# Two graph tiles shown and searched in halves, and attention scores handed from engine to engine in two parts

## The chip, the core and the metric

The kernel runs as one program on one core of a Trainium2 chip. The metric is the device time of one execution in microseconds (us), as the median of several executions. The engines of the core are named as in the profile: PE (TensorE, the matmuls, with PEld for the loading of their weights), DVE (VectorE), ACT (ScalarE), POOL (GpSimd) and SP (SyncE, which here only starts DMAs).

## The reference, cut to what matters

The input is x of 2048 rows by 128 and an adjacency matrix of 2048 by 2048. Four blocks follow each other, each added to x.

```python
# 1. graph attention, 4 heads of 32
e = src[:, :, None] + dst.T[None, :, :]
e = jnp.where(e > 0, e, ALPHA * e)
e = jnp.where(mask, e, NEG_INF)
attn = jax.nn.softmax(e, axis=-1)
out = jnp.einsum('nhm,mhd->nhd', attn, h)
# 2. product-key memory: each token and each of 8 heads picks 16 rows of a table,
#    their weighted sums are the keys and values of a causal attention
k = jnp.einsum('bnhk,bnhkd->bnhd', kv_scores, keys_table[ind])
v = jnp.einsum('bnhk,bnhkd->bnhd', kv_scores, values_table[ind])
sim = jnp.einsum('bihd,bjhd->bhij', q, k)
attn = jax.nn.softmax(jnp.where(causal, sim, neg), axis=-1)
out = jnp.einsum('bhij,bjhd->bhid', attn, v)
# 3. a second graph block: softmax of adj * (x @ H_v) over each row, times x
# 4. 32 small experts, one for each token
```

## The kernel before

The 2048 rows are 16 tiles of 128. A plan (`plan_steps`) lists items, and each engine goes through that one list in its own program order. Engines meet only at semaphores.

- **graph** items compute the graph attention of tiles 0 and 1, all four heads in one go. Tile 0 runs alone, before any table row can be asked for; tile 1 runs while the rows of tile 0 are gathered.
- **step** items follow, four to a tile n. A step holds up to three things side by side: one graph head of a later tile (`m`), the choice of table rows for two of the eight memory heads of tile n+1 (`p`), and the attention of two heads of tile n against all earlier tiles (`q`, n blocks of 128 columns). The steps with q = 13 are the last ones with a graph head, those with q = 14 have only a choice beside the attention, those with q = 15 the attention alone.
- **end** and **own** items close a tile; `own` is the attention of a tile to itself.

POOL gathers the table rows: 2048 indirect DMAs (L733), 128 for each tile, into a ring of four slots with four DMAs each. PE turns a slot into weighted sums (L784). A pair of slots is one `fetch`, and the plan spreads 16 fetches over the items of a tile. POOL may refill a slot once PE has used it (`rows_used`), so it can be at most 16 DMAs ahead of PE.

**A graph head** goes through five stages. PE shows it: eight matmuls write 2048 columns of `wide`, four PSUM banks (L864, L865). ACT bends it, a Relu over all 2048 columns into `bent` (L1084). DVE searches it: one custom instruction adds, writes the logits and keeps the row's maximum (L1303). ACT takes the exponential (L1090). PE turns and sums it (`sum_head`): 16 transposes into `turn` (L803), four copies by ACT (L1029), 16 matmuls into `acc` (L812), after which DVE writes `g_out` (L1314). In the items of tiles 0 and 1 PE shows all four heads, each after DVE's search of the head ahead, and only then begins to sum.

**An attention head** of a step: PE writes q blocks of scores into `wide` (`scores_of`, L921, at most 512 columns a matmul), DVE takes the maximum of a row (L1331) and negates it (L1333), ACT takes the exponential into `att_p` with its row sum (L1138), PE turns and sums with the values (L803, L812, `values_of`). The two heads of a step share `wide` and `att_p`. DVE does the work of a step in this order: the search of the graph head, the maximum of the even head, `pick_keys`, `g_out`, `pick_pairs` (which ends with `top_d`, L1376), the maximum of the odd head, `pick_rows`. ACT waits for `top_d` ahead of its copies for the even head's values. The odd head's exponential overwrites `att_p`, so it waits until PE has turned the even head.

After POOL's last gather come tile 15 to itself and blocks 3 and 4.

## Time and profile before

| | us |
|---|---|
| median of three runs | 3116.81 |
| lowest and highest run | 3112.66, 3124.49 |
| profiled execution, its own time | 3114.16 |
| its span in the trace | 3112.4 |
| first and last of POOL's gathers start at | 174.6, 2847.0 |

| engine | busy us | share of the span |
|---|---|---|
| PE | 2109.8 | 68% |
| DVE | 1763.5 | 57% |
| ACT | 1039.7 | 33% |
| POOL | 2003.3 | 64% |

The span has three stages. Up to 174.6 us nothing is gathered: tile 0 is taken through its graph heads (37.8 to 93.3 us) and then through its choice of rows. From 174.6 to 2847 us POOL gathers. The rest is the tail. No engine is busy all the time in the middle stage, so the busy shares alone tell little; what ends the waits there is read from the rows further down.

### The profile page before, as it was taken

What the parts mean: (1) busy time and instruction counts of PE and PEld (TensorE: products, weight loads), DVE (VectorE), ACT (ScalarE), POOL (GpSimd) and SP (SyncE); (2) the same over time, 40 slices, a digit from 0 to 9 for tenths busy, and PEclk for the clock granted to TensorE, in tenths of its full rate; (3) what the DMA queues carried; (4) which work ended last, traced back from release to release, by engine and by line L of the source; (5) the groups of instructions that cost most, each with busy time, mean ns of one, the idle gap of its engine ahead of it and who ended that gap; (6) DMA issues with size and microseconds to landing.
All of it is one profiled execution on the core that took longest, in us unless ns stands there. A gap on an engine that the chain in (4) does not pass through costs nothing.

```text
span 3112.4 us, 41159 instructions
## 1 busy us (share of the span) xinstructions
PE 2109.8 (68%) x13440; PEld 1405.7 (45%) x13498; DVE 1763.5 (57%) x6187; ACT 1039.7 (33%) x1971; POOL 2003.3 (64%) x2075
## 2 busy tenths in 40 slices
PE   5255564657576666757686868686877867585788
PEld 3134342424353444535454545454554545353443
DVE  3636564656566564746565657566664756345741
ACT  3133232323232333324242434343433423232642
POOL 0056777777777777777777777777767677775000
PEclk8667686868687887878797989798998979797899
DMA  2023434343444444343434343434334343443310
GB/s 60 16 78 109 129 112 136 113 137 113 122 126 124 128 122 128 110 141 111 140 113 139 109 139 111 137 107 135 109 100 123 100 123 108 125 146 120 132 38 7
DMA packets 172565, 348.15 MB, mean 112 GB/s; under 512 B 38816, under 2 KB 93760, under 8 KB 170176
## 3 DMA queue, kind: packets, MB, share of 16 engines
q0 software_dynamic: 98304, 268.57, 30.1%
q1 hardware_dynamic: 71408, 71.71, 7.3%
q10 hardware_dynamic: 2640, 5.24, 0.5%
q8 instruction: 108, 1.77, 0.2%
q14 instruction: 105, 0.86, 0.1%
HBM read 333.83 MB, written 11.53 MB: 111 GB/s over the span
## 4 chain that ended last, share of the span: by engine, by line
POOL 33%; PE 26%; DVE 16%; issue 13%; ACT 7%; DMA 3%; DVEq 2%; SPq 0%; ACTq 0%; POOLq 0%
POOL ring L733 33%; PE acc L812 7%; PE turn L803 3%; PE wide L921 3%; DMA ring<-in_kv_table,idxT 3%; DVE kv L1303 2%; PE rowsum L784 2%; PE acc L401 2%; PE wide L865 2%; ACT att_p L1084 2%; ACT pt_sb L1029 1%; DVE att_m L1331 1%; PE wide L864 1%; ACT att_p L1138 1%; DVE pos L1374 1%
## 5 line engine op out<-in xcount | busy, mean ns | idle before, releaser
L733 POOL DMA_INDIRECT ring<-in_kv_table,idxT x2048 | 1995.3, 974 | 847.4 <-issue 606.2
L812 PE MATMUL acc<-kv,pt_sb 128*128 128x128 f32 x3968 | 591.8, 302 | 114.3 <-ACT pt_sb L1029 114.2
L784 PE MATMUL rowsum<-ring,w_block 128*32 128x256 f32 x4096 | 348.0, 441 | 428.5 <-DMA ring<-in_kv_table,idxT 423.6
L812 PEld LDWEIGHTS acc<-kv,pt_sb 128*128 128x128 f32 x3968 | 535.4, 211 | 161.3 <-ACT pt_sb L1029 161.3
L1029 ACT ACTIVATE pt_sb<-turn 128x512 f32<-128x512 f32 (+3 forms) x544 | 291.6, 558 | 351.0 <-PE turn L803 350.4
L784 PEld LDWEIGHTS rowsum<-ring,w_block 128*32 128x32 f32 x4096 | 100.5, 116 | 638.8 <-DMA ring<-in_kv_table,idxT 466.2
L921 PE MATMUL wide<-kv,qT 128*128 128x512 f32 (+3 forms) x576 | 268.3, 601 | 110.5 <-DVE gs L1303 84.8
L1331 DVE TENSOR_REDUCE att_m<-wide 128x1 f32<-128x128 f32 (+14 forms) x120 | 146.9, 1224 | 181.0 <-PE wide L921 175.6
L1303 DVE CUSTOM_DVE_ANT_0 kv<-wide,att_p 128x2048 f32<-128x2048 f32 x56 | 128.3, 2291 | 204.9 <-ACT att_p L1084 201.0
L921 PEld LDWEIGHTS wide<-kv,qT 128*128 128x128 f32 x576 | 111.7, 211 | 238.0 <-issue 237.1
L803 PE MATMUL turn<-ident,att_p 128*128 128x128 f32 x960 | 161.7, 304 | 81.0 <-ACT kv L1046 65.6
L1036 ACT ACTIVATE sums_sb<-rowsum 128x256 f32<-128x256 f32 x128 | 48.8, 381 | 436.5 <-PE rowsum L784 436.5
L803 PE MATMUL turn<-ident,kv 128*128 128x128 f32 x1024 | 172.5, 310 | 21.7 <-ACT kv L1046 13.5
L803 PEld LDWEIGHTS turn<-ident,att_p 128*128 128x128 f32 x960 | 123.2, 156 | 113.3 <-ACT kv L1046 79.5
L1084 ACT ACTIVATE att_p<-wide,src 128x2048 f32<-128x2048 f32 x56 | 110.1, 1966 | 185.1 <-PE wide L865 185.1
L1090 ACT ACTIVATE kv<-kv,gs 128x2048 f32<-128x2048 f32 x64 | 128.0, 2001 | 108.7 <-DVE gs L1306 108.7
L1147 ACT ACTIVATE top_e<-top_d 128x32 f32<-128x32 f32 x64 | 14.7, 229 | 447.1 <-DVE top_d L1376 447.1
L803 PEld LDWEIGHTS turn<-ident,kv 128*128 128x128 f32 x1024 | 137.5, 161 | 53.3 <-issue 39.8
L1138 ACT ACTIVATE att_p<-wide,att_nm 128x128 f32<-128x128 f32 (+14 forms) x120 | 133.5, 1113 | 10.2 <-DVE att_nm L1333 9.8
L1286 DVE TENSOR_TENSOR w_block<-wT,row_head 128x128 f32<-128x128 f32 x128 | 37.0, 290 | 156.6 <-PE rowsum L784 151.8
L865 PE MATMUL wide<-dst,sel_head 96*128 96x512 bf16 x256 | 114.8, 448 | 10.2 <-issue 3.1
L1314 DVE TENSOR_SCALAR g_out<-acc,gs 128x32 f32<-128x32 f32 x64 | 16.0, 251 | 160.4 <-PE acc L812 157.9
(245 smaller groups left out, 3123.6 us busy)
## 6 DMA issues: line engine op xcount, KB each, us to landing
ring<-in_kv_table,idxT POOLq DMA_INDIRECT x2048
kv<-in_adj SPq DMA_DIRECT2D x27, 1024.0 KB, 5.3
wq_pair<-in_Wq SPq DMA_DIRECT2D x64, 128.0 KB
v_dram<-sums_sb SPq DMA_DIRECT2D x128, 64.0 KB
kv<-v_dram SPq DMA_DIRECT2D x16, 512.0 KB, 4.0
att_p<-in_Wo SPq DMA_DIRECT2D x16, 512.0 KB, 5.5
kv<-in_adj ACTq DMA_DIRECT2D x5, 1024.0 KB, 8.1
x_dram<-x SPq DMA_DIRECT2D x17, 64.0 KB
```

Source lines behind the costliest of these rows:

```text
L733: pool.indirect_dma_start(ring[:, slot, i, :], None, kv_table, bass.IndirectOffsetOnAxis(idxT[:, r % 2, u:u + 1], 0))\
L784: mm = pe.matmul(rowsum[32 * k:32 * k + 32, 0:ROW], w_block[:, at:at + 32], ring[:, slot, k, :], start=(tk == 0), stop=(tk == 3))
L803: mm = pe.transpose(turn[q % 2][:, b * P:(b + 1) * P], probs[:, col:col + P], ident[:, :])
L812: mm = pe.matmul(dst, pt_sb[:, q % 2, b * P:(b + 1) * P], rhs(4 * q + b), start=(q + b == 0), stop=(q == len(widths) - 1 and b == widths[q ...
L865: mm = pe.matmul(wide[:, cols], sel_head[:, m % STEPS, :], dst3[:, cols], start=False, stop=True)
L921: mm = pe.matmul(wide[:, c * 512:c * 512 + w * P], qT[:, h, :], kv[:, 4 * c:4 * c + w, h * P:(h + 1) * P], start=True, stop=True)
L1029: act.activation(pt_sb[:, q % 2, 0:w * P], turn[q % 2][:, 0:w * P], ACT.Copy).then_inc(copied, 1)
L1084: act.activation(bent, wide[:, 0:N], ACT.Relu, bias=src4[:, m // STEPS, m % STEPS:m % STEPS + 1], scale=4.0).then_inc(gat_bent, 1)
L1090: act.activation(probs, probs, ACT.Exp, bias=gs[:, s, 1:2], scale=SLOPE, accum_out=gs[:, s, 2:3]).then_inc(gat_exp, 1)
L1138: act.activation(att_p[:, 0:q * P], wide[:, 0:q * P], ACT.Exp, bias=att_nm[:, h:h + 1], accum_out=att_sum[:, h:h + 1]).then_inc(p_made, 1)
L1303: dve.tensor_tensor_reduce(probs, wide[:, 0:N], bent, 1.0, -3e38, ALU.add, ALU.max, gs[:, s, 0:1]).then_inc(dst_used, 1)
L1331: dve.reduce_max(att_m[:, h:h + 1], wide[:, 0:q * P], AX)
```

## The change

Two things are changed, and no tile or row is computed otherwise.

First, the graph items of tiles 0 and 1 work in halves of two banks (1024 columns). PE may show half u of a head once DVE has searched half u of the head ahead; ACT bends and DVE searches each half by itself, and DVE joins the two maxima. The last of the four heads is no longer shown ahead of the first sum but behind it. ACT's order changes with that, and so do the places at which DVE prepares weight blocks.

Second, for tiles with more than eight earlier blocks (q of 9 to 15) the scores come in two parts, the first of 1024 columns and the second of the rest. PE signals each part, DVE takes a maximum of each and joins them, ACT takes two exponentials with two row sums. PE may write a part of the odd head's scores once ACT has read that part of the even head's.

```diff
+            def show_halves(m):
+                pe.wait_ge(hide_ready, m // STEPS + 1)
+                for u in range(2):
+                    after(pe, fast_used, 2 * m + u - 1)
+                    for c in range(2 * u, 2 * u + 2):
...
+                    mm.then_inc(fast_shown, 1)
...
-                for s in range(STEPS):
-                    after(pe, dst_used, first + s)
-                    show_head(first + s)
-                    if s == 1:
-                        fetch(it["fetch"][0])
+                show_halves(first)
+                show_halves(first + 1)
+                fetch(it["fetch"][0])
+                show_halves(first + 2)
                 for s in range(STEPS):
...
                     sum_head(first + s, fast_dst[s])
+                    if s == 0:
+                        show_halves(first + 3)
...
-                        for c, w in enumerate(widths):
...
-                        mm.then_inc(s_made, 1)
+                        for i, part in enumerate(parts(q)):
+                            if h % 2:
+                                pe.wait_ge(p_made, parts_before(q, h - 1) + i + 1)
+                            for c in range(HALF * i, HALF * i + len(part)):
...
+                            mm.then_inc(s_made, 1)
...
-                    act.activation(att_p[:, 0:q * P], wide[:, 0:q * P], ACT.Exp, bias=att_nm[:, h:h + 1],
-                                   accum_out=att_sum[:, h:h + 1]).then_inc(p_made, 1)
+                    for i, part in enumerate(parts(q)):
+                        lo, hi = 512 * HALF * i, 512 * HALF * i + P * sum(part)
+                        act.activation(att_p[:, lo:hi], wide[:, lo:hi], ACT.Exp, bias=att_nm[:, h:h + 1],
+                                       accum_out=att_part[:, i, h:h + 1]).then_inc(p_made, 1)
...
+                for u in range(2):
+                    cols = slice(u * N // 2, (u + 1) * N // 2)
+                    dve.wait_ge(fast_bent_in, 2 * m + u + 1)
+                    dve.tensor_tensor_reduce(probs[:, cols], wide[:, cols], bent[:, cols], 1.0, -3e38, ALU.add, ALU.max,
+                                             own_m[:, u:u + 1]).then_inc(fast_used, 1)
+                dve.drain()
+                dve.tensor_tensor(gs[:, s, 0:1], own_m[:, 0:1], own_m[:, 1:2], ALU.max)
...
+                    for i, part in enumerate(parts(q)):
...
+                        dve.wait_ge(s_made, parts_before(q, h) + i + 1)
+                        dve.reduce_max(own_r[:, i:i + 1], wide[:, lo:hi], AX)
+                    dve.drain()
+                    dve.tensor_tensor(att_m[:, h:h + 1], own_r[:, 0:1], own_r[:, 1:2], ALU.max)
```

In an own item of d of 9 and more, DVE also adds the two row sums (one more small instruction and a drain).

**ACT in the graph item of tile 0**, in a row. `kv<-wide,src` is a bend, `kv,gs<-kv,gs` an exponential, `pt_sb<-turn` a copy for a sum. Before:

```order
L1084 ACTIVATE kv<-wide,src 128x2048 [waits gat_shown] x2
L1090 ACTIVATE kv,gs<-kv,gs 128x2048 [waits gat_logit]
L1084 ACTIVATE kv<-wide,src 128x2048 [waits gat_shown]
L1090 ACTIVATE kv,gs<-kv,gs 128x2048 [waits gat_logit]
L1084 ACTIVATE kv<-wide,src 128x2048 [waits gat_shown]
L1029 ACTIVATE pt_sb<-turn 128x512 [waits gat_turned] x8
L1090 ACTIVATE kv,gs<-kv,gs 128x2048 [waits gat_logit]
L1029 ACTIVATE pt_sb<-turn 128x512 [waits gat_turned] x4
L1090 ACTIVATE kv,gs<-kv,gs 128x2048 [waits gat_logit]
L1029 ACTIVATE pt_sb<-turn 128x512 [waits gat_turned] x4
```

And now:

```order
L1127 ACTIVATE kv<-wide,src 128x1024 [waits fast_shown] x4
L1133 ACTIVATE kv,gs<-kv,gs 128x2048 [waits gat_logit]
L1127 ACTIVATE kv<-wide,src 128x1024 [waits fast_shown] x2
L1133 ACTIVATE kv,gs<-kv,gs 128x2048 [waits gat_logit]
L1065 ACTIVATE pt_sb<-turn 128x512 [waits gat_turned] x4
L1127 ACTIVATE kv<-wide,src 128x1024 [waits fast_shown] x2
L1133 ACTIVATE kv,gs<-kv,gs 128x2048 [waits gat_logit]
L1065 ACTIVATE pt_sb<-turn 128x512 [waits gat_turned] x4
L1133 ACTIVATE kv,gs<-kv,gs 128x2048 [waits gat_logit]
L1065 ACTIVATE pt_sb<-turn 128x512 [waits gat_turned] x8
```

The bends are eight of 1024 columns instead of four of 2048; the last head's bend and the third head's exponential now stand between the copies of the first sum and those of the second.

**DVE in the first step with q = 13**, from the graph head's search to the start of `pick_keys`. Before:

```order
L1303 ISA kv,gs<-wide,att_p 128x2048 [waits gat_summed,gat_bent]
L1303 ISA gs 128x1
L1306 TENSOR_SCALAR gs<-gs 128x1
L1331 TENSOR_REDUCE att_m<-wide 128x1 [waits att_smade]
L1333 TENSOR_SCALAR att_nm<-att_m 128x1
L1340 MAX best<-sims 128x8 [waits pick_in]
```

And now:

```order
L1349 ISA kv,gs<-wide,att_p 128x2048 [waits gat_summed,gat_bent]
L1349 ISA gs 128x1
L1352 TENSOR_SCALAR gs<-gs 128x1
L1399 TENSOR_REDUCE own_r<-wide 128x1 [waits att_smade] x2
L1401 TENSOR_TENSOR att_m<-own_r 128x1
L1403 TENSOR_SCALAR att_nm<-att_m 128x1
L1410 MAX best<-sims 128x8 [waits pick_in]
```

One reduction has become two, each with its own wait for PE, and one small instruction that joins them.

**PE in the same step**, from the end of the graph head's sum to the odd head's scores and the fetch behind them. `att_p` in brackets is the semaphore that counts exponentials. Before:

```order
L812 MATMUL acc<-kv,pt_sb 128x128 [waits gat_copied]
L812 MATMUL acc<-kv,pt_sb 128x128 x3
L921 MATMUL wide<-kv,qT 128x512 [waits att_p]
L921 MATMUL wide<-kv,qT 128x512 x2
L921 MATMUL wide<-kv,qT 128x128
L784 MATMUL rowsum<-ring,w_block 32x256 [waits row_in2]
```

And now:

```order
L832 MATMUL acc<-kv,pt_sb 128x128 [waits gat_copied]
L832 MATMUL acc<-kv,pt_sb 128x128 x3
L958 MATMUL wide<-kv,qT 128x512 [waits att_p]
L958 MATMUL wide<-kv,qT 128x512
L958 MATMUL wide<-kv,qT 128x512 [waits att_p]
L958 MATMUL wide<-kv,qT 128x128
L804 MATMUL rowsum<-ring,w_block 32x256 [waits row_in2]
```

A second wait stands in the middle of the odd head's scores. No instruction has moved past a fetch on PE in the steps.

## Rows read from the trace of the kernel before

**Rows 1.** Groups of instructions, shapes apart, and the page's chain by engine

```profile
L733 POOL DMA_INDIRECT ring<-in_kv_table,idxT x2048 | 1995.3, 974 | 847.4 <-issue 606.2 <-ACT idxT L1171 168.3 <-PE rowsum L784 72.9
...
POOL 33%; PE 26%; DVE 16%; issue 13%; ACT 7%; DMA 3%; DVEq 2%; SPq 0%; ACTq 0%; POOLq 0%
```

**Rows 2.** POOL's waits in 170:420, 2000:2189, 2189:2542, 2542:2850: total us, times, longest

```profile
POOL ring L733 <- PE rowsum L784: 22.6, 11, 7.1
...
POOL ring L733 <- PE rowsum L784: 6.8, 3, 2.6
...
POOL ring L733 <- PE rowsum L784: 26.2, 8, 5.4
...
POOL ring L733 <- PE rowsum L784: 7.4, 7, 2.6
```

**Rows 3.** Timeline of tile 0's graph heads: start, duration, engine, line, [idle before <-releaser]

```profile
49.59 1.97 ACT L1084 ACTIVATE kv<-wide,src 128x2048 f32<-128x2048 f32 x1 [6.17 <-PE wide L865]
51.59 2.29 DVE L1303 CUSTOM_DVE_ANT_0 kv<-wide,kv 128x2048 f32<-128x2048 f32 x1 [5.44 <-ACT kv L1084]
53.95 0.61 PE L864 MATMUL wide<-kv,identb 128*128 128x512 bf16 x1 [4.39 <-DVE gs L1303]
67.43 1.07 ACT L1029 ACTIVATE pt_sb<-turn 128x512 f32<-128x512 f32 x2
72.88 0.25 DVE L1314 TENSOR_SCALAR g_out<-acc,gs 128x32 f32<-128x32 f32 x1 [2.70 <-PE acc L812]
93.28 0.25 DVE L1314 TENSOR_SCALAR g_out<-acc,gs 128x32 f32<-128x32 f32 x1 [6.01 <-PE acc L812]
```

**Rows 4.** Groups, shapes apart: count | busy us, mean ns | idle before

```profile
L1138 ACT ACTIVATE att_p<-wide,att_nm 128x1664 f32<-128x1664 f32 x8 | 13.2, 1647 | 0.0
L1138 ACT ACTIVATE att_p<-wide,att_nm 128x1024 f32<-128x1024 f32 x8 | 8.9, 1116 | 0.1
L1138 ACT ACTIVATE att_p<-wide,att_nm 128x640 f32<-128x640 f32 x8 | 6.3, 793 | 0.0
L1138 ACT ACTIVATION_READ_ACCUMULATOR att_p<-wide,att_nm 128x1 f32 x120 | 24.5, 204 | 0.0
L1331 DVE TENSOR_REDUCE att_m<-wide 128x1 f32<-128x1664 f32 x8 | 15.1, 1891 | 12.9 <-PE wide L921 12.6
L1331 DVE TENSOR_REDUCE att_m<-wide 128x1 f32<-128x1024 f32 x8 | 9.8, 1224 | 9.6 <-PE wide L921 9.3
L1331 DVE TENSOR_REDUCE att_m<-wide 128x1 f32<-128x640 f32 x8 | 6.6, 824 | 5.7 <-PE wide L921 5.3
```

**Rows 5.** Timeline of tile 1's graph item and behind it; last row, the chain's landing of a gather

```profile
230.48 1.07 PE L784 MATMUL rowsum<-ring,w_block 128*32 128x256 f32 x16
237.63 0.25 DVE L1314 TENSOR_SCALAR g_out<-acc,gs 128x32 f32<-128x32 f32 x1 [6.12 <-PE acc L812]
253.20 0.95 POOL L733 DMA_INDIRECT ring<-in_kv_table,idxT  x1 [7.12 <-PE rowsum L784]
...
377.68 2.78 DMA ring<-in_kv_table,idxT
```

**Rows 6.** The chain in a step with q = 13; last row, the timeline's odd scores there

```profile
2404.68 4.75 PE wide L921 x8
2409.45 1.89 DVE att_m L1331
2422.31 0.10 DVE top_d L1376
2427.14 1.74 ACT att_p L1138 x2
...
2416.41 2.96 PE L921 MATMUL wide<-kv,qT 128*128 128x512 f32 x8
```

**Rows 7.** Timeline, a gather beside DVE instructions with two inputs in SBUF, small and large

```profile
241.39 0.95 POOL L733 DMA_INDIRECT ring<-in_kv_table,idxT  x1 [0.30 <-issue]
241.44 0.16 DVE L1206 TENSOR_TENSOR rs<-rs 128x1 f32<-128x1 f32 x1
...
2839.22 1.76 DVE L1541 TENSOR_TENSOR kv<-kv,mix_keys 128x1536 f32<-128x1536 f32 x1
2839.57 2.23 POOL L733 DMA_INDIRECT ring<-in_kv_table,idxT  x1 [0.30 <-issue]
```

More of the change, by code:

```diff
@@ L202, in build_network @@
         att_sum = sb("att_sum", [P, H])
+        att_part = sb("att_part", [P, 2, H])
         own_m = sb("own_m", [P, H])
@@ L1319, in graph @@
                 for s in range(STEPS):
-                    graph_logits(first + s, fast_dst[s], fast_bent[s])
+                    fast_logits(first + s, fast_dst[s], fast_bent[s])
                     if s == 1:
```

73 lines of the change are left out of this document (55 added, 18 removed).

## The prediction

> **What bounds the kernel now.** I first read what POOL waits for, since it owns a third of the chain [rows 1]. Its 2048 gathers are busy for 1995 us and lie 0.30 us apart at best ("issue"). That is 2048 x (0.974 + 0.30) = 2609 us of the 2672 us between the first gather and the last. The rest is waiting for PE: 72.9 us in 57 waits. So in the middle stage POOL sets the time, and a faster PE, DVE or ACT is worth only what POOL waits for them, plus whatever comes ahead of the first gather, which is a serial stretch of 168.3 us of idle POOL.
>
> Where POOL waits is the next view [rows 2]. Taking 0.3 us off each wait (the gap is there anyway), 170:420 holds 22.6 - 3.3 = 19.3 us, 2000:2189 (q = 11) 5.9, 2189:2542 (q = 12 and 13) 23.8, and 2542:2850 (q = 14 and 15) 5.3. In the first stretch the longest wait is 7.1 us, right behind tile 1's graph item [rows 5]. All the edits can win is inside these 35 us of late waits, these 19, and the stretch ahead of 174.6.
>
> **Part 1, tile 0's graph item (no gather runs yet, all is on the path).** Before, the four heads go round one after another: 51.59 to 53.95 is DVE's search, then PE shows in 3.6 us, ACT bends in 1.97 [rows 3]. That is 8.0 us a head, PE idle for 4.4 of them. The item ends with g_out at 93.28. Price of a half: bending 1024 columns is not in the trace; the nearest row is the exponential of 1024 columns at 1.12 us, and the full sizes cost 1.97 in both. DVE's half search: the reduction of 1024 takes 1.22, so 1.23 with its accumulator read. PE's half: four matmuls, about 1.9 us from start to release. One half thus takes 1.9 + 1.1 + 1.25 = 4.3 us, and two halves overlap.
>
> I laid the new order on this, from PE's start at 37.8. ACT gets the halves of head 0 at 39.7 and 41.4, those of head 1 at 44.1 and 45.8, then takes the first exponential (2.1 us, to 48.9), head 2 to 51.3, the second exponential to 53.3. Only then come the copies of the first sum. From the first copy to g_out is 5.4 us, 67.43 to 72.88 [rows 3], so the first sum ends at 58.7. Now PE shows head 3 (3.4 us), ACT bends its last half until 63.2 and takes the third exponential until 65.3; the second sum's copies wait for that, and it ends at 70.7. The fourth exponential fits in behind the copies, and the last two sums take 6.1 to 6.5 us each: g_out at 83.8. With PE at its higher clock in the shows this becomes 82.3. I take 83.3, a gain of **10.0 us**. Bounds: 7 if the first sum runs wholly at the lower clock, 12 if everything is at the higher one.
>
> **Part 2, tile 1's graph item (POOL runs beside it).** The same order would again end some 10 us earlier, but now four fetches stand between the sums, and each needs gathers that have landed. Fetch 5, the last one in the item, needs gathers 33 to 40. POOL starts them 1.25 us apart from 174.6: the 40th is out at 224.3, and a row lands some 2.8 us after its start [rows 5], so at about 226. By my reckoning PE is ready at 223.9, so it waits 2 us for DMA, uses the rows until 227.1 and sums until 233.2. Before, this fetch was at 230.48 and g_out at 237.63 [rows 5]. The gain is 4.4 us at most, and 2.5 if the sums ahead run at the lower clock; I take **4.0**. From there to the end of the first tile's steps PE, DVE and ACT go on as before and POOL is behind them, so the 7.1 us wait becomes 3.1 and the later ones (3.3 us each, once a step) stay.
>
> **Part 3, attention in two parts (q of 9 to 15).** The row to look at is the chain in a step with q = 13 [rows 6]: scores 4.75 us, then DVE's maximum 1.89, then `pick_keys` and `pick_pairs` up to `top_d` at 2422.31, then the even head's values, then the odd head's exponential (1.74), values, the next head's show. In steps where POOL waits, everything in it counts.
> - Even maximum. The first 1024 columns are done by DVE while PE writes the rest, which leaves 640 columns, 0.82 us instead of 1.89 [rows 4], plus one joining instruction and its drain, some 0.24. Gain 0.83 us with q = 13, 14 and 15. With q = 11 and 12 PE's second part is so short that the first reduction hides less: 0.3 and 0.55. With q = 9 it is -0.1, but POOL hides that.
> - Two exponentials instead of one: 1.12 + 0.79 against 1.65, and one more accumulator read of 0.20 of which about half overlaps [rows 4]; the net loss is 0.25 us. For the odd head it is on the chain. For the even head it moves the graph head's sum by 0.25; DVE reaches `g_out` 0.8 earlier than before and the sum has about that slack, so I count nothing.
> - Odd maximum, 0.35 us dearer: it lies 2.7 us ahead of the exponential that uses it, hidden. Were that cover gone, it would cost 0.35 a step.
> - Odd scores released in parts: with a graph head PE comes to them long after the exponential, nothing. With q = 15 they follow it directly, and a first part released 0.85 us earlier counts.
>
> Net per waiting step 0.58 us for q = 13 and 14, 0.2 to 0.5 for q = 11 and 12, 1.45 for q = 15. Steps that POOL waits in: four each for q = 12 and 13, three for 11, two for 14, one for 15. That makes 1.8 + 2.3 + 0.9 + 1.2 + 1.45 = 7.7. Against it stands 0.24 us for the added row sums in the last own item, and some 0.4 us at the end, where PE gets ahead of POOL, DVE starts its large two-input instructions earlier and one more gather takes 2.2 us instead of 0.95 [rows 7]. **7.0 us**, between 2 (the even exponential does delay the sum) and 10.
>
> **The sum.** 10.0 + 4.0 + 7.0 = 21.0 us. Against the profiled execution's 3114.2 that gives 3093.2; it ran 2.6 us under the median, and against 3116.8 the result is 3095.8. I say 3096.
>
> **The rivals.**
> *A. ACT becomes the bound of the graph items.* It has two halves and an exponential in every round, 4.1 us, and its copies wait for two exponentials. If each of the four sums loses one more exponential of 2.0 us, part 1 falls to 3 and part 2 to 1, and with part 3 at 4 the time is 3109. For it: PE's idle time in the sums is ended by ACT. Against: two of those exponentials are in my timeline already. 0.13.
> *B. DVE's new small instructions hold up POOL.* There are 56 joining maxima, each with two inputs in SBUF; a large one of that kind goes with gathers of 2.23 us, but beside a small one (0.16 us) the gather takes its usual 0.95 [rows 7]. If each did delay a gather by its own 0.16 us, that is 9 us and the time 3105. The row speaks against it. The Trainium skill ("GPSIMD Engine Reference", section "8. Key points") says that GpSimd shares its SBUF interfaces with VectorE and contends with DVE instructions that have two SBUF inputs, and makes no exception for small ones; by that rule this rival would hold. 0.06.
> *C. Slower: PE loses its clock in the late steps.* Scores cost 4.75 us at the lower clock for half of their matmuls and 2.96 at the higher one [rows 6], 1.8 us apart. If the new wait inside the odd scores, and earlier waits, leave PE one more such stretch in each of 28 late steps, that is 50 us, all of it where POOL waits or comes to wait: 3146. It decides from 20 steps on, where it eats 21 + 16 us. Against: the change shortens waits, it makes none longer than 1 us. 0.04.
> *D. The clock rises in the shows.* With PE busy for most of a round instead of half, the shows of tile 0 run at 0.22 us a matmul and the forecast falls by 3 to 4 us, to 3092. 0.10.
> *E. The halves don't overlap at all* (the change doesn't do what it says). PE's waits after every fourth matmul and ACT's eight bends speak against it; then only part 3 is left, 3110. 0.02.
>
> **How the numbers follow.** My forecast has 0.65, A 0.13, D 0.10, B 0.06, C 0.04, E 0.02. The forecast's own bounds are 7 + 2.5 + 2 = 11.5 and 12 + 4.4 + 10 = 26.4 us, so 3105 to 3090; taking in D and half a per mille of spread between runs, and most of B, I give 3087 to 3106. A measurement here can tell about 0.5%, 15.6 us, which lies at 3101.2. The forecast is beyond it except for a fifth of its range near the low bound of gains: faster 0.65 x 0.88 + 0.10 + 0.05 = 0.72; slower 0.04; the rest, 0.24, is no difference.
>
> **What would show it.** In the changed profile: tile 0's last g_out at 82 to 85 us instead of 93.28 (part 1; at 90, A). First gather at 164 to 166 instead of 174.6. Tile 1's last g_out 58.5 us behind the first gather instead of 63, with a DMA wait of PE ahead of its last fetch (part 2; none, and my reckoning of the item is off). POOL's waits on PE fall from 72.9 to about 60 us: the 7.1 becomes 3 and the late 35 become 27. In the chain of a step with q = 13, 0.8 to 0.9 of maximum behind the scores, and a period of 34.9 instead of 35.5 us; were it unchanged, the even exponential holds the sum. The gathers' mean of 974 ns unchanged (higher by 4 ns or more: B). The tail behind the last gather, 265 us, unchanged within 1. I am wrong altogether if the first gather comes at 170 or later, or if late waits grow.

## The result, and the profile after

| | kernel before | changed kernel |
|---|---|---|
| median | 3119.49 us (3112.66 to 3124.49, 10 runs) | 3106.60 us (3099.97 to 3108.78, 10 runs) |
| ratio to before, 95% interval | | 0.9951 (0.9934 to 0.9967) |
| profiled execution: time, span | 3114.16, 3112.4 | 3107.72, 3106.0 |

The change takes off 12.9 us by the medians and 15.3 by the ratio, of the 21.0 forecast. The medians lie 0.4% apart, under the 0.5% from which the prediction would have said "faster", with 0.72; the interval lies wholly below 1, so the kernel did become faster, by less than that. The forecast started from 3116.8, the median of three runs; with ten it is 3119.5. Against the range of 3087 to 3106 the median of 3106.6 is 0.6 us too high, 10.6 over the 3096 named. One run of the kernel before, beside the last group of experiments, took 3377.6 us at a granted clock of 0.61 instead of some 0.82; it is a slow run, and nothing here is compared with it.

The profile after, in the order of [rows 1 to 6]. The group of the gathers with its idle time, and the chain by engine:

```profile
L753 POOL DMA_INDIRECT ring<-in_kv_table,idxT x2048 | 1999.0, 976 | 836.4 <-issue 607.7
...
POOL 36%; PE 24%; DVE 15%; issue 14%; ACT 6%; DMA 2%; DVEq 2%; SPq 0%; ACTq 0%; POOLq 0%
```

POOL owns a little more of the chain than in [rows 1], PE a little less. Its waits (total us, times, longest), the whole span first, then 160:420, 1600:2000, 2000:2185, 2185:2540 and 2540:2850:

```profile
POOL ring L753 <- ACT idxT L1217: 165.4, 1, 165.4
POOL ring L753 <- PE rowsum L804: 63.3, 52, 5.3
...
POOL ring L753 <- PE rowsum L804: 16.1, 9, 4.1
...
POOL ring L753 <- PE rowsum L804: 5.3, 9, 1.9
...
POOL ring L753 <- PE rowsum L804: 7.0, 3, 2.9
...
POOL ring L753 <- PE rowsum L804: 21.3, 7, 4.7
...
POOL ring L753 <- PE rowsum L804: 8.4, 7, 5.3
```

The 63.3 us in all come near the "about 60" that the prediction named. With 0.3 us off each, as before, the first stretch fell from 19.3 to 13.4 us and those from 2000 on from 35.0 to 31.6, not to 27. The tail behind the last gather stayed as it was, 265.9 us (265.4 before). Tile 0's graph heads, timeline of PE, ACT and DVE, beside [rows 3]:

```profile
41.27 0.61 PE L886 MATMUL wide<-kv,identb 128*128 128x512 bf16 x1 [2.02 <-ACT dst L1057]
...
43.20 1.11 ACT L1127 ACTIVATE kv<-wide,src 128x1024 f32<-128x1024 f32 x1 [1.98 <-PE wide L887]
...
57.55 2.07 PE L832 MATMUL acc<-kv,pt_sb 128*128 128x128 f32 x8 [2.74 <-ACT pt_sb L1065]
...
61.80 2.01 PE L832 MATMUL acc<-kv,pt_sb 128*128 128x128 f32 x16
...
65.18 0.38 PE L887 MATMUL wide<-dst,sel_head 96*128 96x512 bf16 x1
...
69.27 1.94 PE L823 MATMUL turn<-ident,kv 128*128 128x128 f32 x8 [3.72 <-DVE g_out L1374]
...
65.87 1.23 DVE L1361 CUSTOM_DVE_ANT_0 kv<-wide,kv 128x1024 f32<-128x1024 f32 x1 [9.09 <-ACT kv L1127]
...
68.87 0.25 DVE L1374 TENSOR_SCALAR g_out<-acc,gs 128x32 f32<-128x32 f32 x1
...
90.46 0.25 DVE L1374 TENSOR_SCALAR g_out<-acc,gs 128x32 f32<-128x32 f32 x1 [6.20 <-PE acc L832]
```

The halves work as described: ACT bends 1.93 us behind PE's start (1.9 forecast). But the item starts 3.4 us later than before and takes 49.2 us where it took 55.5 and was to take 45.5. The row to see is 69.27: PE has shown head 3 by 65.6 and then stands 3.72 us, waiting for `g_out`. The first sum had ended at 63.8. DVE idles 9.09 us up to 65.87, but its order puts head 3's search ahead of head 0's `g_out`, so it waits for PE's show and ACT's bend first.

Tile 1's item and what follows it, timeline, beside [rows 5]; the item's reference is the first gather, at 171.73:

```profile
171.73 1.12 POOL L753 DMA_INDIRECT ring<-in_kv_table,idxT  x1 [165.43 <-ACT idxT L1217]
...
223.45 0.64 PE L804 MATMUL rowsum<-ring,w_block 128*32 128x256 f32 x8 [1.18 <-DMA ring<-in_kv_table,idxT]
...
230.17 0.25 DVE L1374 TENSOR_SCALAR g_out<-acc,gs 128x32 f32<-128x32 f32 x1 [7.88 <-PE acc L832]
...
245.43 0.95 POOL L753 DMA_INDIRECT ring<-in_kv_table,idxT  x1 [3.05 <-PE rowsum L804]
```

58.4 us from the first gather to the last `g_out` against 63.0, DMA ends the wait ahead of the last fetch, and the wait of 7.12 us is one of 3.05. The chain in a step with q = 13, beside [rows 6]:

```profile
2395.01 4.75 PE wide L958 x8
2399.78 0.82 DVE own_r L1399
...
2416.64 1.98 ACT att_p L1184 x4
```

And the timeline's gathers that PE releases at the start and at the end of this step:

```profile
2392.71 0.94 POOL L753 DMA_INDIRECT ring<-in_kv_table,idxT  x1 [1.95 <-PE rowsum L804]
...
2427.65 0.94 POOL L753 DMA_INDIRECT ring<-in_kv_table,idxT  x1 [4.17 <-PE rowsum L804]
```

The maximum behind the scores is 0.82 us instead of 1.89, the exponential 1.98 instead of 1.74, and the step 34.94 us long, as forecast. The 35.5 us that it is set against did not stand for every profile of the kernel before, as shown further down.

### The profile page after: what moved, and what is told of

It reads as the page before. It is cut to its first block, busy times and chain, and to the rows that moved or that the text cites. A ratio compares the mean times of both kernels' runs of the same rounds, so it can differ in the third digit from the quotient of the medians.

```text
span 3106.0 us, 41551 instructions
## 1 busy us (share of the span) xinstructions
PE 2111.2 (68%) x13498; PEld 1404.6 (45%) x13498; DVE 1779.8 (57%) x6330; ACT 1054.6 (34%) x2091; POOL 2006.6 (65%) x2075
## 4 chain that ended last, share of the span: by engine, by line
POOL 36%; PE 24%; DVE 15%; issue 14%; ACT 6%; DMA 2%; DVEq 2%; SPq 0%; ACTq 0%; POOLq 0%
POOL ring L753 36%; PE acc L832 7%; PE wide L958 3%; PE turn L823 3%; DMA ring<-in_kv_table,idxT 2%; DVE kv L1349 2%; PE acc L421 2%; PE rowsum L804 1%; ACT att_p L1120 1%; ACT att_p L1184 1%; ACT pt_sb L1065 1%; DVE pos L1444 1%; DVE scratch L1436 1%; PE wide L461 1%; PE wide L454 1%
## 5 line engine op out<-in xcount | busy, mean ns | idle before, releaser
L958 PE MATMUL wide<-kv,qT 128*128 128x512 f32 (+3 forms) x576 | 258.1, 582 | 102.0 <-DVE gs L1349 87.2
L1072 ACT ACTIVATE sums_sb<-rowsum 128x256 f32<-128x256 f32 x128 | 48.9, 382 | 453.8 <-PE rowsum L804 453.7
L1399 DVE TENSOR_REDUCE own_r<-wide 128x1 f32<-128x1024 f32 x112 | 103.6, 955 | 111.8 <-PE wide L958 109.2
L1184 ACT ACTIVATE att_p<-wide,att_nm 128x1024 f32<-128x1024 f32 (+7 forms) x176 | 147.2, 843 | 4.6 <-DVE att_nm L1403 4.1
L895 PE MATMUL wide<-kv,identb 128*128 128x512 bf16 x224 | 94.5, 422 | 1.4 <-DVE kv L1657 1.4
```

Of the source, the lines that this page charges most:

```text
L895: pe.matmul(wide[:, cols], identb[:, :], edge_hide[:, cols], start=True, stop=False)
L958: mm = pe.matmul(wide[:, c * 512:c * 512 + w * P], qT[:, h, :], kv[:, 4 * c:4 * c + w, h * P:(h + 1) * P], start=True, stop=True)
L1184: act.activation(att_p[:, lo:hi], wide[:, lo:hi], ACT.Exp, bias=att_nm[:, h:h + 1], accum_out=att_part[:, i, h:h + 1]).then_inc(p_made, 1)
L1399: dve.reduce_max(own_r[:, i:i + 1], wide[:, lo:hi], AX)
```

## The experiments

Twelve experiments, three of them repeats, ran in three groups of four, each group on one chip with its own runs of the kernel before (medians 3119.82, 3118.97 and 3123.13). Runs of one kernel lie up to 25 us apart, so a ratio tells parts of 3 or 4 us only weakly, and the profiles decide about the mechanisms. There is one profile of each experiment. This table is what the text below reads; *item 0* is from PE's first show to tile 0's last `g_out`, *item 1* from the first gather to tile 1's last `g_out`, *early* and *late* are POOL's waits for PE in 160:420 and from 1600 on, with 0.3 us off each (the stretches are shifted with the first gather).

| kernel | median us (runs) | ratio to before | item 0 | item 1 | early | late |
|---|---|---|---|---|---|---|
| before | 3119.5 (10) | | 55.5 | 63.0 | 19.3 | 36.4 |
| b1_before_again | 3123.8 (1) | | 55.4 | 61.1 | 16.5 | 41.1 |
| changed | 3106.6 (10) | 0.9951 (0.9934 to 0.9967) | 49.2 | 58.4 | 13.4 | 34.2 |
| a1_after_again | 3104.8 (6) | 0.9952 (0.9935 to 0.9970) | 48.9 | 58.4 | 13.4 | 31.1 |
| e1_graph_alone | 3109.0 (12) | 0.9960 (0.9944 to 0.9976) | 49.0 | 58.4 | 13.5 | 38.8 |
| e2_att_alone | 3111.4 (12) | 0.9967 (0.9952 to 0.9981) | 55.4 | 61.0 | 16.6 | 36.3 |
| e3_gout_early | 3105.1 (8) | 0.9953 (0.9933 to 0.9972) | 45.8 | 59.6 | 16.6 | 34.5 |
| e4_one_exp | 3097.3 (6) | 0.9928 (0.9906 to 0.9950) | 49.2 | 58.4 | 13.5 | 34.2 |
| e4b_one_exp_again | 3105.5 (6) | 0.9948 (0.9930 to 0.9965) | 49.4 | 58.5 | 13.5 | 39.0 |
| e5_more_joins | 3113.4 (12) | 0.9979 (0.9965 to 0.9994) | 48.9 | 58.4 | 13.5 | 46.7 |
| e7_all_shown_first | 3101.4 (6) | 0.9941 (0.9926 to 0.9956) | 42.7 | 58.6 | 12.5 | 34.3 |
| e9_best_parts | 3098.3 (6) | 0.9928 (0.9905 to 0.9950) | 45.9 | 58.5 | 13.1 | 28.9 |
| e10_filler | 3094.0 (6) | 0.9907 (0.9889 to 0.9925) | 44.1 | 58.5 | 14.3 | 31.4 |
| e11_more_filler | 3092.1 (6) | 0.9913 (0.9892 to 0.9933) | 41.7 | 60.8 | 17.1 | 24.1 |

### Each half of the change alone

The graph heads alone, by giving all four chunks of a row to the first part, so that attention is handed on whole:

```diff
-    HALF = 2
+    HALF = 4
```

> The graph items of tiles 0 and 1 in halves, attention scores as before. Theory G (nearly all of the change's gain is ahead of the first gather and in tile 1's item, as the two traces put it): tile 0's item takes 49 us instead of 55.5, tile 1's last g_out comes 58.5 us behind the first gather instead of 63, and the time is 10 us under the kernel before, 3 at most over the changed kernel. Theory S (the two parts share the gain evenly, as 14 to 7 in the forecast, scaled to the 12.9 measured): 8 to 9 us under before. Theory N (the gain in tile 1's item is given back, since POOL meets PE later anyway): 6 us under before.

The attention in parts alone, with tile 0's and tile 1's items as before:

```diff
     def alone(m):
-        return m + 1 - 2 * STEPS
+        return m + 1
...
-                show_halves(first)
-                show_halves(first + 1)
-                fetch(it["fetch"][0])
-                show_halves(first + 2)
+                for s in range(STEPS):
+                    after(pe, dst_used, first + s)
+                    show_head(first + s)
+                    if s == 1:
+                        fetch(it["fetch"][0])
...
-                    if s == 0:
-                        show_halves(first + 3)
```

> The attention scores in two parts, the graph items as before. My forecast for this part was 7 us under the kernel before (2 to 10). Theory G: 2 to 3 us under before, POOL's late waits for PE (beyond 2000 us) 2 to 3 us less than before. Rival (the extra instructions of ACT and DVE eat the gain): no difference, or up to 2 us slower.

Measured: 10.8 and 8.5 us under the kernel before, where both together gave 12.9 to 14.2. By their intervals they are 7.5 to 17.5 and 5.9 to 15.0. So the time of e1 is the 10 us of theory G, but that of e2 is not G's 2 to 3 us: it lies above them, near the 7 us first forecast. The profiles tell the parts apart better. e1 has the changed kernel's items and its early waits, and the late waits of the kernel before. e2 has the items of the kernel before; its late waits are 2.5 us under the mean of the three profiles that hand attention on whole (36.4, 41.1, 38.8: 38.8). That is what its profile shows of attention in parts. Its early waits, 1.3 us under the mean of the two profiles with the old items, and its gathers' busy sum, 1.8 us under theirs, lie in stretches and in work that the edit doesn't touch, and even with them it is 5.6 us, just under its interval; the profiled execution of e2 is also the longest of its twelve runs. The size of this part is thus not settled: 2.5 us by the one profile, 8.5 by the runs. That both halves together gave less than the sum of the two medians is within these intervals; no row shows one disturbing the other.

### The wait that the forecast had missed

Head 0's output goes ahead of head 3's search on DVE, in both items:

```diff
                 for s in range(STEPS):
+                    if s == 3:
+                        graph_head_out(first)
                     fast_logits(first + s, fast_dst[s], fast_bent[s])
...
-                for s in range(STEPS):
+                for s in range(1, STEPS):
                     graph_head_out(first + s)
```

> The changed kernel, with DVE's g_out of the first graph head moved ahead of the search of the last head's halves, in tiles 0 and 1. Theory W (PE's 3.7 us of waiting for g_out ahead of the second sum is a wait that the change brought in): PE starts the second sum's transposes 3.5 us earlier; the copies are then held by the third exponential alone, and tile 0's item is 1.5 us shorter, with the second sum at the higher clock 2.5 to 3 us shorter; the time 2 to 3 us under the changed kernel. Rival (the third exponential holds the second sum in any case): the wait changes its name to ACT and the item stays within 0.5 us.

Tile 0's item fell to 45.8 us, 3.4 less. The timeline, PE's second sum and the last `g_out`; then tile 1's last fetch, sum and `g_out`:

```profile
63.41 1.04 PE L823 MATMUL turn<-ident,kv 128*128 128x128 f32 x8
67.37 1.16 PE L832 MATMUL acc<-kv,pt_sb 128*128 128x128 f32 x8 [2.93 <-ACT pt_sb L1065]
...
85.22 0.25 DVE L1374 TENSOR_SCALAR g_out<-acc,gs 128x32 f32<-128x32 f32 x1 [6.20 <-PE acc L832]
...
166.44 1.12 POOL L753 DMA_INDIRECT ring<-in_kv_table,idxT  x1 [160.15 <-ACT idxT L1217]
...
218.12 0.64 PE L804 MATMUL rowsum<-ring,w_block 128*32 128x256 f32 x8 [2.30 <-DMA ring<-in_kv_table,idxT]
...
220.18 2.07 PE L832 MATMUL acc<-kv,pt_sb 128*128 128x128 f32 x8
...
226.07 0.25 DVE L1374 TENSOR_SCALAR g_out<-acc,gs 128x32 f32<-128x32 f32 x1 [10.26 <-PE acc L832]
```

The wait for `g_out` is gone, and the second sum turns at once; what ends its next wait is ACT, whose third exponential lies ahead of the copies, just as my timeline had laid it. The length is within 0.3 us of the 45.5 that I had forecast for the changed kernel. In tile 1 the same edit loses: the last fetch starts 51.7 us behind the first gather in both kernels, since that is when its rows are there, and PE, which reached it earlier, idled 2.30 us instead of 1.18 and ran the first eight matmuls of the sum in 2.07 us instead of 1.16. From the fetch to the end of the item the granted clock was 0.79, and 1.00 in the changed kernel. That item is 1.2 us longer, and the early waits grew by 3.2. The median gain over the changed kernel is therefore within the noise.

The other way to have DVE's search behind it is to show and bend head 3 ahead of the first sum:

```diff
                 show_halves(first + 2)
+                show_halves(first + 3)
...
-                    if s == 0:
-                        show_halves(first + 3)
```

(ACT's `bend_halves(first + 3, fast_bent[3])` moves in the same way, behind the second exponential.)

> The changed kernel with the fourth graph head shown and bent ahead of the first sum, not behind it, so that DVE has its search behind it before the first sum ends. Theory (DVE's order, search of the fourth head and then the first output, is what the second sum waits for): the wait of 3.7 us on g_out ahead of the second sum is gone, or under 1 us, but the first sum starts one show later; the first g_out moves from 27.4 to some 31 us behind PE's first show, the second from 36 to 37 or 38, the item from 48.9 to 50 or 51; time 3105 to 3109. Rival (the wait on g_out is not from DVE's order but from DVE's own work): the wait stays over 2 us and the item grows to 53 or more.

Measured 42.7 us, 7 to 8 less than I expected and the shortest item without unread matmuls on PE. Two rows of its timeline and its last `g_out`:

```profile
55.83 1.16 PE L832 MATMUL acc<-kv,pt_sb 128*128 128x128 f32 x8 [1.29 <-ACT pt_sb L1064]
...
61.03 1.06 PE L823 MATMUL turn<-ident,kv 128*128 128x128 f32 x8 [0.43 <-DVE g_out L1372]
...
80.20 0.25 DVE L1372 TENSOR_SCALAR g_out<-acc,gs 128x32 f32<-128x32 f32 x1 [6.20 <-PE acc L832]
```

The granted clock in it (stretch, its us, PE's busy time and instructions, PEclk as a share of full speed, then DMA), and below that of the changed kernel:

```profile
37.00:50.00 13.00, 10.59 (x24) 0.50 0.01 1
50.00:59.00 9.00, 6.27 (x45) 1.00 0.00 0
```

```profile
41.00:54.00 13.00, 10.86 (x27) 0.51 0.01 1
54.00:62.00 8.00, 5.26 (x34) 0.79 0.00 0
62.00:66.00 4.00, 3.56 (x24) 1.00 0.00 0
66.00:77.00 11.00, 7.73 (x47) 0.69 0.00 0
```

The first three heads' shows run at 1.2 GHz in both kernels. Then e7's show of head 3 runs at 2.4 GHz, 0.38 us a matmul where the shows ahead of it take 0.63, in time in which the changed kernel's PE waits for ACT's exponentials: 1.29 us of waiting are left of 2.74. All that follows stays at 1.00, where the changed kernel falls back to 0.79 and 0.69. I had charged this order with one more show on the path, but the first sum ends 23.1 us behind PE's start, where it ended 22.5 us behind it in the changed kernel: what the show costs ahead of the sum comes back in the wait and in the clock. All of it, the missed wait included, is 6.3 us of the item. The median is 3 to 5 us under the changed kernel's.

### One exponential instead of two

The maxima stay in parts; ACT takes each head's exponential in one instruction (and DVE no longer adds two row sums in an own item):

```diff
-                    for i, part in enumerate(parts(q)):
-                        lo, hi = 512 * HALF * i, 512 * HALF * i + P * sum(part)
-                        act.activation(att_p[:, lo:hi], wide[:, lo:hi], ACT.Exp, bias=att_nm[:, h:h + 1],
-                                       accum_out=att_part[:, i, h:h + 1]).then_inc(p_made, 1)
+                    act.activation(att_p[:, 0:q * P], wide[:, 0:q * P], ACT.Exp, bias=att_nm[:, h:h + 1],
+                                   accum_out=att_part[:, 0, h:h + 1]).then_inc(p_made, len(parts(q)))
```

> The changed kernel with the maxima in two parts but one exponential for each attention head, as before. Theory P (the prices of the forecast): the odd exponential is 0.25 us shorter in each late step that POOL waits for, 14 steps, and with q = 15 the odd scores start 0.85 us later: 2 to 3 us faster than the changed kernel. Rival H (the even exponential holds the graph head's sum): 0.5 us a step, 5 to 7 us faster. Rival Z: the late waits are set by PE's clock and not by these fractions, no difference that can be measured (within 2 us).

It gave 22.5 us, and I first took that as proof that the second exponential costs 5 to 9. So it ran again:

> The changed kernel with one exponential for each attention head, its maxima still in two parts, once more. Its first result was 22.5 us under the kernel before, 9 us more than the changed kernel's gain, but its profile had POOL's late waits only 2.5 us shorter than the changed kernel's mean. Theory (the second exponential costs its 0.25 us in some 14 waiting steps): 3 to 4 us under the changed kernel's 3105 to 3107, so 3101 to 3103. Rival (it also moves the graph heads' sums and costs 5 to 9): 3096 to 3099 again. The first to the second waiting step of tile 13 should take 34.65 us again against the changed kernel's 34.94 by both.

The second time it gave no more than the changed kernel. The twelve runs together have a median of 3102.4, the changed kernel's sixteen 3105.6: about 3 us, in line with 0.25 us in 14 waiting steps, but these runs come from several chips, and the two medians of e4 alone lie 8 us apart. The step shows that size (e4's gathers behind the same waits as in the changed kernel's last fence of the first section):

```profile
2393.01 0.94 POOL L753 DMA_INDIRECT ring<-in_kv_table,idxT  x1 [1.82 <-PE rowsum L804]
...
2427.65 0.95 POOL L753 DMA_INDIRECT ring<-in_kv_table,idxT  x1 [3.91 <-PE rowsum L804]
```

34.64 us against 34.94. But over all three steps of tile 13 both profiles of it give 100.6 us where the changed kernel's give 100.2: the third step took 33.4 instead of 32.3, and what lengthened it was not looked into. So the forecast's 0.25 us a step is confirmed in the step it was worked out for, whether anything of it reaches the total is not (the late waits are 34.2 and 39.0 us, no less than the changed kernel's), and the larger reading of the first six runs has fallen.

### What a microsecond on DVE's maximum costs, and rival B

Six more joins of one column, with two inputs in SBUF, ahead of each join in the late steps, 336 in all:

```diff
                     dve.drain()
+                    for j in range(6):
+                        dve.tensor_tensor(own_r[:, 2 + j:3 + j], own_r[:, 0:1], own_r[:, 1:2], ALU.max)
                     dve.tensor_tensor(att_m[:, h:h + 1], own_r[:, 0:1], own_r[:, 1:2], ALU.max)
```

> The changed kernel with six more joining maxima (two inputs in SBUF, one column each) behind every joining maximum of the late attention steps, 336 instructions more. Theory (small instructions of that kind don't hold up a gather; they only lengthen DVE's chain by some 0.06 to 0.1 us each): gathers' mean 974 to 977 ns as in the changed kernel, each maximum's path longer by 0.4 to 0.6 us, and POOL's late waits longer by as much a waiting step, 3112 to 3120 us. Rival (each one delays a gather by its own time or more): gathers' busy sum up by 30 us or more, mean 990 ns or more, 3135 us or more.

DVE's and POOL's groups in it (count | busy us, mean ns), and between them the six joins of one maximum in the step with q = 13:

```profile
L1402 DVE TENSOR_TENSOR own_r<-own_r 128x1 f32<-128x1 f32 x336 | 28.9, 155 | 4.2
...
2403.36 0.51 DVE L1402 TENSOR_TENSOR own_r<-own_r 128x1 f32<-128x1 f32 x6
...
L753 POOL DMA_INDIRECT ring<-in_kv_table,idxT x2048 | 1993.1, 973 | 844.9 <-issue 605.3 <-ACT idxT L1217 161.3 <-PE rowsum L804 78.3
```

The gathers are not slower for 28.9 us of such work (were each to delay a gather by its own time, the mean would be 14 ns higher); 973 ns is the lowest mean of any profile. Rival B is out. The Trainium skill ("GPSIMD Engine Reference", section "8. Key points") names contention with instructions that have two SBUF inputs and makes no exception for one column; here the trace differs. The cost is in the waits: 46.7 us late, 14 over the changed kernel's mean of two, while the gathers' own busy sum is 7.4 us less than the mean of these two. What both come to is the time from the first gather to the last, 2674.5 us against 2668.4 and 2667.9: 6.3 us more (8.6 by the medians of this chip). The six joins overlap each other. From the first reduction to the negation the maximum takes 2.89 us instead of 2.50, so 0.4 us more stands ahead of each even exponential, within the 0.4 to 0.6 expected. The three steps of tile 13 are 1.5 us longer together, 101.7 against 100.2, or 0.5 a step. By these numbers the 6.3 us are worth some 13 to 16 waiting steps (an estimate), which agrees with the 14 of the forecast; with one profile, and gathers that differ by as much as the effect, it is no proof of the count.

### Is it the run or the kernel?

The changed kernel once more:

> The changed kernel once more, beside the two that follow, so that their differences need no comparison across chips. Every theory expects some 3106.6 us. If the lower clock in the first steps of tiles 12 and 14 belongs to the times at which the steps follow one another, this profile shows POOL's waits of about 4.7 us near 2221 and 5.3 us near 2568 again; if it is chance, at least one of them is near 2 us as before the change. The start of tile 0's item (41.3 us in the first profile, 38.7 before the change) should scatter between 38 and 41.5 if it is chance.

In the first profile, POOL waited 4.69 us in the first step of tile 12, where it had waited 2.10 before. The two profiles of the same kernel there, the first one's even scores and gather, then the second one's:

```profile
2190.47 4.51 PE L958 MATMUL wide<-kv,qT 128*128 128x512 f32 x6 [1.98 <-DVE gs L1349]
...
2221.07 0.94 POOL L753 DMA_INDIRECT ring<-in_kv_table,idxT  x1 [4.69 <-PE rowsum L804]
```

```profile
2189.08 2.84 PE L958 MATMUL wide<-kv,qT 128*128 128x512 f32 x6
...
2219.38 0.94 POOL L753 DMA_INDIRECT ring<-in_kv_table,idxT  x1 [2.29 <-PE rowsum L804]
```

1.7 us more for the same six matmuls, at a granted clock of 0.62 instead of 1.00, and 2.4 more of waiting (another such wait, 5.27 us near 2568, was 4.36 in the second profile): this belongs to the run. So does the start. PE's projections ahead of tile 0, in before's first profile, the changed kernel's first and its second:

```profile
27.74 3.05 PE L760 MATMUL wide<-kv 128*128 128x136 f32 x24 [1.97 <-ACT kv L1007]
```

```profile
27.47 5.81 PE L780 MATMUL wide<-kv 128*128 128x136 f32 x24 [1.97 <-ACT kv L1043]
```

```profile
27.36 4.74 PE L780 MATMUL wide<-kv 128*128 128x136 f32 x24 [1.97 <-ACT kv L1043]
```

The edits do not touch these 24 matmuls, and over all fourteen profiles PE's first show starts between 37.4 and 41.3 us. The Trainium skill ("TensorE: Matmul & The Clock Gate", section "What's actually happening") says that how many matmuls run at the low clock varies from run to run of one kernel; the rows agree, 5.81 and 4.74 us for the same 24 in two profiles of one kernel. The kernel before, once more:

> The kernel before, once more, for a second profile of it. POOL's waits of 0.6 us and more from 1600 us on were 36.4 us in its first profile with 0.3 us taken off each, 38.8 with only the graph heads in halves, and 34.2 and 31.1 in two profiles of the changed kernel. Theory (the attention in parts is worth some 3.6 us there, about half of the 7 forecast): 35 to 40 us again, and 35.5 us again from the first to the second waiting step of tile 13. Rival (the waits scatter by as much as the change moves them): 31 to 34.

Late waits of 41.1 us, above the 35 to 40 expected: two profiles of one kernel differ by 4.7 there, as much as the attention in parts brings. From the first to the second waiting step of tile 13 it took 35.1 us, not the 35.5 expected, so that of the 0.58 us by which this step had seemed to gain only 0.13 is left against this profile. The sum of tile 13's three steps scatters less: 101.2, 100.6 and 101.4 us in the three profiles with attention whole, 100.2, 100.2, 99.8, 100.2 and 100.2 in changed, a1, e2, e3 and e7. That is 0.9 us for three steps, 0.3 a step. The waits of the early stretch were 16.5 us where the first profile had 19.3. The first profile, on which the whole forecast stood, took longer than the others in tile 1's item and less than most in its start.

### The version that beats both

e9 has one exponential and puts head 0's output early in tile 0 alone (`if s == 3 and first == 0:`); e10 adds matmuls that nobody reads, into `rowsum`, where PE idled:

```diff
+            def filler(n):
+                for _ in range(n):
+                    pe.matmul(rowsum[:, :], identb[:, :], edge_hide[:, 0:512], start=True, stop=True)
+
+            pe.wait_ge(hide_ready, 1)
+            filler(6)
...
                 show_halves(first)
+                if first == 0:
+                    filler(2)
                 show_halves(first + 1)
                 fetch(it["fetch"][0])
+                if first == 0:
+                    filler(2)
...
+                    if copied is gat_copied and count == 0 and q == 0:
+                        filler(7)
+                    if copied is gat_copied and count == CH and q == 0:
+                        filler(4)
                     pe.wait_ge(copied, count + q + 1)
```

e11 has nine in the last place instead of four.

> The changed kernel with one exponential for each attention head (its maxima still in two parts) and, in tile 0's item alone, the first head's output ahead of the fourth head's search. Theory (two steps of the forecast failed: the second sum waits for an output that DVE gives only behind its last search, and the second exponential of even heads delays the sum behind it): 3.8 us from the first edit, seen as a tile 0 item of 45.8 us from PE's first show to the last g_out instead of 49.2, and 5 to 9 us from the second, so 3094 to 3098, below each of the two edits alone. Tile 1's item ends 58.5 us behind the first gather, not 59.7, since there the order is the changed kernel's and its last fetch waits for DMA anyway. Rival (the second exponential is worth its 0.25 us a waiting step and no more, 14 steps): 3099 to 3100. Rival (what is won ahead of the first gather comes back as longer waits of POOL): 3100 or more, with early waits over 16 us.

> The kernel before this one in the list with matmuls that nobody reads: six of 512 columns in the start, two behind each of the first two shows of tile 0, seven and four while PE waits for the first copies of the first two sums. They keep PE busy where it idled. Theory (tile 0's shows and first sum run at the lower clock because PE was mostly idle ahead of them): the shows' matmuls take 0.38 instead of 0.63 us each, the first sum's eight matmuls 1.2 instead of 2.1, and tile 0's item falls from 45.8 to 41 to 43 us, the whole to 3 to 4 us under the kernel without them. Rival (each show waits for ACT and DVE anyway, 4.3 us a round, so a faster PE is worth little and the filler itself lies in the way): item 45 to 47 us, time unchanged within 2 us. Slower by 2 us or more: the filler is in the path and the clock does not rise.

> The changed kernel with one exponential for each attention head, the first head's output ahead of the fourth head's search in tile 0, and the unread matmuls in the start and in tile 0, of which nine instead of four lie ahead of the second sum, where the clock had fallen again at 64.7 us. Theory: the second sum's matmuls stay at the higher clock and its g_out comes 1.5 to 2 us sooner, 10.5 us behind the first instead of 12.0; tile 0's item 42 to 42.6 us instead of 44.1, the whole 3092 to 3094. Rival (the nine matmuls run into the copies' end and hold the sum up by as much as the clock gives): unchanged within 0.5 us in the profile.

e9's item and tile 1 came as expected; its 3098.3 us are just above the 3094 to 3098 of the theory. That is 6.5 us under a1, on the same chip, of which 3.0 are tile 0's item; 3.5 are left for the exponential, under the 5 to 9 that this theory gave it. As expected came also e10's shows, at 0.38 us a matmul from the fifth on; its item lost only 1.8 us, not 3 to 5, since in the second sum the clock had fallen again, and each show waits for ACT and DVE. With nine there too it is 41.7. Of those 2.4 us, 1.6 lie between the first two `g_out` (10.3 us, 12.0 in e10), as expected, and 0.8 in the first show, which ran wholly at 0.38 us a matmul in this run. The granted clock in the shows and in the first sum, in e9 and then in e11:

```profile
39.50:53.00 13.50, 11.17 (x30) 0.52 0.00 1
53.00:62.00 9.00, 6.22 (x43) 0.81 0.00 0
```

```profile
37.00:50.00 13.00, 9.32 (x43) 1.00 0.00 0
50.00:59.00 9.00, 8.13 (x61) 1.00 0.01 2
```

The two kernels differ in nothing but the unread matmuls, so the idle time that these filled is what the low clock followed. The item of e9 is 45.9 us and that of e11 41.7: the clock is worth 4.2 us here. In tile 1, e11's item is 2.4 us longer: the rows of its last fetch are there 52.9 us behind the first gather instead of 51.7, PE has waited 2.09 us for them, and what follows takes 1.2 us more, as in e3. None of its edits lies there, and why the rows came later stays open. The whole times of e9, e10 and e11 (3098.3, 3094.0, 3092.1) fit a gain of some 4 us, but their intervals overlap; it is the item that shows it. e11's late waits of 24.1 us, 5 to 7 under e9's and e10's, lie where the three kernels are the same. e10 and e11 are 29 and 27 us under the kernel before by their ratios of 0.9907 and 0.9913, and 11 to 14 under the changed kernel. e7's order together with these was not tried.

## Why the prediction was right or wrong, point by point

Taking the profiles in groups (before, b1 and e2 for the old items; changed, a1 and e1 for the new; before, b1 and e1 against changed, a1, e2, e3 and e7 for attention), the gain is 6.4 us in tile 0's item, 4.1 in the early waits (17.5 to 13.4), 4.7 in the late ones (38.8 to 34.1), and 1.9 lost in the gathers' busy sum (1997.7 to 1999.6). That makes 13.3, and the medians give 12.9. The near match is in part luck, since two profiles of one kernel differ by up to 4.7 in one of these terms, and the ratio of the runs gives 15.3.

- **What bounds the kernel: right.** Everything won is ahead of the first gather or in POOL's waits. e5 shows it from the other side: what is added to DVE comes out as POOL's waits and as a longer way from the first gather to the last.
- **Part 1, 10.0 us forecast, 6.4 measured: the failed step.** "Now PE shows head 3, ACT bends its last half until 63.2 and takes the third exponential until 65.3; the second sum's copies wait for that" looked only at ACT. It left out that the second sum also waits for head 0's `g_out`, and that DVE gives this behind head 3's search. The wait measures 3.72 us, my item was 3.7 short, and without the wait (e3) it has the length forecast. The first gather, which was to make the prediction "wrong altogether" at 170 or later, stood at 171.7 in the first profile, of which some 3 us were the run's clock in the start, and at 169.3 in the second; the late waits, the other such sign, did not grow. That the shows run at the lower clock was in the sum, and was right (0.51).
- **Part 2, 4.0 us forecast: right, with the mechanism.** 58.4 us behind the first gather where I had said 58.5, the DMA wait ahead of the last fetch, the wait of 7.1 us now 3.05. 4.6 us against the first profile, 2.6 against two others of the old item: the forecast started from the longest of the three, so that its 4.0 was met is in part luck.
- **Part 3, 7.0 us forecast, some 4.7 measured, less about 2 in gathers.** The terms of the step of q = 13 came out as forecast (0.82 us of maximum, 1.98 of exponential). Two things failed. The sum was wrong in itself: with 0.3 and 0.55 us won and 0.25 lost, q = 11 and 12 net 0.05 and 0.3 us a step, not "0.2 to 0.5", so that three and four such steps give 1.35 us where 0.9 + 1.8 stands, and the part would have been 5.7. And "net per waiting step" times 14 assumed steps otherwise alike. Over the three steps of tile 13 the gain is 0.3 us a step, not 0.58: in the first profiles of both kernels 0.58 in the first step, 0.54 in the second and a loss of 0.13 in the third. Why the third gains nothing stays open; that first steps of a tile differ by 2.4 us between two runs of one kernel through PE's clock blurs the rest. It was inside the bounds of 2 to 10. "For the even head I count nothing" was not shown wrong: e4 and e4b together gain about 3 us by one exponential, which the odd heads alone can explain, and which is itself within the noise.
- **Rivals.** A (ACT bound) did not happen: the item had ended at 90.46 as A said, but from a start 3.4 us later, and the wait in it was for DVE; e3, which leaves ACT's work as it is, gained 3.4 us. B fell by e5. C did not come; the clock moved the waits of single steps by some 2 us but no more. D did not happen in the changed kernel (0.51 in the shows), and e11 shows what it would have brought, 4.2 us, near the 3 to 4 it was given. E fell by the row at 43.20, ACT at work on the first half while PE showed the second.
- **"Gathers' mean unchanged": nearly.** 976 and 978 ns against 974 and 977. Gathers of more than 1.2 us number 109 or 110 in the three profiles with attention whole, 115, 121 and 115 in changed, a1 and e7, but 111 in e2 and 105 in e5, and 111 to 120 in the six others. Why some gathers take longer with attention in parts, if they do, was not settled.

## What to carry to other kernels

When several engines work through heads in an order written by hand, list for every step all that it waits for, and look for each in the other engine's program order: the wait that was missed stood in a line that the change had not touched. Fill an engine's known wait with work that must be done anyway before putting that work behind the wait; on PE this also kept the clock up here, which was worth 4.2 us of tile 0's item (e11 against e9) where putting the output early was worth 3.4 (e3). And where two profiles of one kernel differ by as much as an effect, sum the effect over several profiles, or repeat the run: e4's ratio of 0.9928 was 0.9948 the second time, with the same code.

## What the runs showed of the hardware that was not expected

- Matmuls that nobody reads, put where PE idled, held PE at 2.4 GHz through tile 0's item (e11: granted clock 1.00, where e9 has 0.52 in the shows and 0.81 in the first sum) and shortened it by 4.2 us, though each runs ahead of work on the path.
- A wait of 2.30 us of PE instead of 1.18 ahead of one fetch was followed by a granted clock of 0.79 instead of 1.00 and by eight matmuls in 2.07 us instead of 1.16, so that arriving earlier at a DMA wait made the item end 1.2 us later.
- Small instructions of DVE with two inputs in SBUF (336 of one column, 28.9 us in all) left POOL's gathers at 973 ns (976 and 978 without them).
